# Wide attention with head columns on partitions and probabilities divided ahead; expert combination without GpSimd

## What was changed

The scores of the second sequence of a tile swap the two heads of a pair, so that `probs` holds the other head in each half; its value rows are swapped in the same way. The probabilities are divided by their sums in SBUF on VectorE, before they are transposed. In the value products the values become the stationary operand and the transposed probabilities the moving one, so that a product has a head's columns on partitions; ScalarE copies the two banks into `heads_t`. The division of the head outputs and their eight transposes are gone. The transposes of the probabilities, the values and the value products move from tile s-4 to tile s-5 of a step, the output product to s-6. In `sparse_experts` the GpSimd additions are gone: VectorE adds both results, and ScalarE scales both when the stage is not gated, else the second alone.

```diff
@@ wide_attention, sizes and stages
-        LAG = 5
+        LAG = 6
-            return s.minus(1), s.minus(3), s.minus(4), s.minus(5)
+            return s.minus(1), s.minus(3), s.minus(4), s.minus(5), s.minus(6)
@@ VectorE
-                    if d.inside(TILES):
-                        dve.wait_ge(inverted, d.at(1, 1))
-                        dve.wait_ge(headed, d.at(1, 1))
-                        if d.past(1):
-                            dve.wait_ge(ht_made, d.at(2, 0))
-                        for h2 in range(2):
-                            nc.vector.tensor_tensor(heads_out[:, :, h2], by_pair(o_bank[h2]),
-                                                    inverse[d.parity][:, :, h2].unsqueeze(2).to_broadcast([P, PAIRS, hd]), ALU.mult
-                                                    ).then_inc(normed, 1)
...
-                        nc.vector.reciprocal(inverse[c.parity][:], total_safe[:]).then_inc(inverted, 1)
+                        nc.vector.reciprocal(inverse[:], total_safe[:]).then_inc(inverted, 1)
+                        dve.wait_ge(inverted, c.at(1, 1))
+                        by_head = probs[c.parity][:].rearrange("p f h k -> p (f h) k")
+                        nc.vector.tensor_tensor(by_head, by_head,
+                                                inverse[:].rearrange("p f h -> p (f h)").unsqueeze(2).to_broadcast([P, HEADS, SEQ]),
+                                                ALU.mult).then_inc(normed, 1)
@@ ScalarE (the copies of v and probs_t follow, now of tile e)
-                            act.wait_ge(ht_made, d.at(2, 1 + n))
-                            nc.scalar.copy(heads_t[:, 4 * n:4 * n + 4].rearrange("p f t -> p (f t)"), t_bank[n][:]).then_inc(ht_taken, 1)
+                            if n == 0:
+                                act.wait_ge(headed, d.at(1, 1))
+                                if d.past(1):
+                                    act.wait_ge(made_y, d.at(1, 0))
+                            nc.scalar.copy(heads_t[:, :, half(n)], by_pair(o_bank[n])).then_inc(ht_taken, 1)
@@ TensorE
-                                    ins = nc.tensor.matmul(s_bank[h2][half(n), f * SEQ:(f + 1) * SEQ], rows[half(h2), f, at:at + SEQ],
+                                    ins = nc.tensor.matmul(s_bank[h2 ^ n][half(n), f * SEQ:(f + 1) * SEQ], rows[half(h2), f, at:at + SEQ],
                                                            keys[half(h2), f, at:at + SEQ], start=True, stop=True)
...
-                    if d.inside(TILES):
-                        pe.wait_ge(normed, d.at(2, 2))
+                    if e.inside(TILES):
+                        pe.wait_ge(normed, e.at(1, 1))
                         for n in range(2):
-                            pe.wait_ge(pt_taken, d.at(2, 1 + n))
                             if n == 0 and s.off % 2 == 1 and p.inside(TILES):
                                 pe.wait_ge(low_taken, halved_step(p).at(1, 1))
+                            if e.past(1):
+                                pe.wait_ge(pt_taken, e.at(2, -1 + n))
                             for g in range(4):
                                 ins = nc.tensor.transpose(t_bank[n][:, g * P:(g + 1) * P],
-                                                          heads_out[:, 4 * n + g].rearrange("p h d -> p (h d)"), w["ident"][:])
-                            ins.then_inc(ht_made, 1)
+                                                          probs[e.parity][:, 4 * n + g].rearrange("p h k -> p (h k)"), w["ident"][:])
+                            ins.then_inc(pt_made, 1)
...
-                            for h2 in range(2):
-                                at = half(n)
-                                ins = nc.tensor.matmul(p_bank[n][half(h2), :], ctx_m[c.off // 2 % slots][:, c.off % 2, at],
+                            for row in range(2):
+                                h2 = row ^ n
+                                ins = nc.tensor.matmul(p_bank[n][half(row), :], ctx_m[e.off // 2 % slots][:, e.off % 2, half(n)],
                                                        w["wide_wv"][:, h2 * 512:(h2 + 1) * 512], start=True, stop=True)
...
-                                    ins = nc.tensor.matmul(o_bank[h2][half(n), f * hd:(f + 1) * hd], probs_t[half(h2), f, half(n)],
-                                                           v[half(h2), n, f], start=True, stop=True)
+                                    rows = half(h2 ^ n)
+                                    ins = nc.tensor.matmul(o_bank[n][half(h2), f * SEQ:(f + 1) * SEQ], v[rows, n, f],
+                                                           probs_t[rows, f, half(n)], start=True, stop=True)
@@ sparse_experts, GpSimd
-                pool.wait_ge(y_taken, len(order))
-                for u in range(UNITS):
-                    pool.wait_ge(second_ready, u + 1)
-                    part = slice(u * UNIT, (u + 1) * UNIT)
-                    nc.gpsimd.tensor_tensor(core.x[:, part], core.x[:, part], y_in[:, 1, part], ALU.add).then_inc(second_added, 1)
@@ VectorE
-                    dve.wait_ge(second_added, u + 1)
-                    dve.wait_ge(y_landed[u], 2 * DMA_INC)
-                    for t in range(UNIT):
-                        at = u * UNIT + t
-                        ins = nc.vector.scalar_tensor_tensor(core.x[:, at], y_in[:, 0, at], weight[:, 0, at:at + 1], core.x[:, at],
-                                                             ALU.mult, ALU.add)
+                    part = slice(u * UNIT, (u + 1) * UNIT)
+                    dve.wait_ge(scaled, u + 1)
+                    if gated:
+                        for t in range(UNIT):
+                            at = u * UNIT + t
+                            ins = nc.vector.scalar_tensor_tensor(core.x[:, at], y_in[:, 0, at], weight[:, 0, at:at + 1], core.x[:, at],
+                                                                 ALU.mult, ALU.add)
+                        ins.then_inc(first_added, 1)
+                    else:
+                        nc.vector.tensor_tensor(core.x[:, part], core.x[:, part], y_in[:, 0, part], ALU.add).then_inc(first_added, 1)
+                    dve.wait_ge(first_added, u + 1)
+                    ins = nc.vector.tensor_tensor(core.x[:, part], core.x[:, part], y_in[:, 1, part], ALU.add)
                     ins.then_inc(added, 1)
@@ ScalarE
-                    for t in range(UNIT):
-                        at = u * UNIT + t
-                        ins = nc.scalar.activation(y_in[:, 1, at], y_in[:, 1, at], ACT.Copy, scale=weight[:, 1, at:at + 1])
-                    ins.then_inc(second_ready, 1)
+                    for k in range(1 if gated else 0, 2):
+                        for t in range(UNIT):
+                            at = u * UNIT + t
+                            ins = nc.scalar.activation(y_in[:, k, at], y_in[:, k, at], ACT.Copy, scale=weight[:, k, at:at + 1])
+                    ins.then_inc(scaled, 1)
```

More of the change, by code:

```diff
@@ L330, in wide_attention @@
         total, total_safe = sb("total", [P, PAIRS, 2]), sb("total_safe", [P, PAIRS, 2])
-        inverse = [sb(f"inverse{n}", [P, PAIRS, 2]) for n in range(2)]
+        inverse = sb("inverse", [P, PAIRS, 2])
         probs_t = sb("probs_t", [P, PAIRS, P])
-        heads_out = sb("heads_out", [P, PAIRS, 2, hd])
         heads_t = sb("heads_t", [P, PAIRS, P])
@@ L344, in wide_attention @@
         summed, safe, inverted = sem("summed"), sem("safe"), sem("inverted")
-        pt_made, pt_taken, headed, normed = sem("pt_made"), sem("pt_taken"), sem("headed"), sem("normed")
-        ht_made, ht_taken, made_y, added = sem("ht_made"), sem("ht_taken"), sem("made_y"), sem("added")
+        normed, pt_made, pt_taken, headed = sem("normed"), sem("pt_made"), sem("pt_taken"), sem("headed")
+        ht_taken, made_y, added = sem("ht_taken"), sem("made_y"), sem("added")
         settled, tile_stats = sem("settled"), sem("tile_stats")
@@ L394, in body @@
                 def body(s):
-                    p, b, c, d = stages(s)
+                    p, b, c, e, d = stages(s)
                     if s.off % 2 == 0 and s.inside(TILES):
@@ L505, in body @@
                         for n in range(2):
-                            act.wait_ge(ht_made, d.at(2, 1 + n))
-                            nc.scalar.copy(heads_t[:, 4 * n:4 * n + 4].rearrange("p f t -> p (f t)"), t_bank[n][:]).then_inc(ht_taken, 1)
-                    if c.inside(TILES):
-                        for n in range(2):
-                            act.wait_ge(v_made, c.at(2, 1 + n))
-                            if n == 0 and c.past(1):
-                                act.wait_ge(headed, c.at(1, 0))
+                            if n == 0:
[4 more added lines that the diff above has]
+                    if e.inside(TILES):
+                        for n in range(2):
+                            act.wait_ge(pt_made, e.at(2, 1 + n))
+                            if n == 0 and e.past(1):
+                                act.wait_ge(headed, e.at(1, 0))
```

(30 more changed lines are left out.)

## The program it belongs to

```python
def _L0_xattn_ref(queries, keys, values, ind_q, ind_k, ind_v, Wq, Wk, Wv, Wo):   # H, HD = 16, 64
    Q = (queries @ Wq).reshape(b, nq, H, HD).transpose(0, 2, 1, 3) * ind_q[:, None, :, None]
    K = (keys @ Wk).reshape(b, nk, H, HD).transpose(0, 2, 1, 3) * ind_k[:, None, :, None]
    V = (values @ Wv).reshape(b, nk, H, HD).transpose(0, 2, 1, 3) * ind_v[:, None, :, None]
    scores = jnp.einsum('bhqd,bhkd->bhqk', Q, K) / jnp.sqrt(jnp.float32(HD))
    attn = jax.nn.softmax(scores, axis=-1) * ind_k[:, None, None, :]
    denom = jnp.sum(attn, axis=-1, keepdims=True)
    attn = attn / jnp.where(denom == 0.0, 1.0, denom)
    out = jnp.einsum('bhqk,bhkd->bhqd', attn, V)
    return out.transpose(0, 2, 1, 3).reshape(b, nq, H * HD) @ Wo

# L2_ffn and L3_ffn: the two best of 8 experts per token, weighted (L3 adds a shared expert)
mixed_output = jnp.sum(topk_expert_outputs * topk_weights[..., None], axis=2)

x = x + _L0_xattn_ref(_layernorm(x), ctx_1024, ctx_1024, mask, mask, mask, Wq, Wk, Wv, Wo)
x = x + _L0_ffn_ref(_layernorm(x), ...)
...
x = x + _L2_ffn_ref(_layernorm(x), ...)
x = x + _L3_xattn_ref(_layernorm(x), ...)
x = x + _L3_ffn_ref(_layernorm(x), ...)
```

## Baseline

| what | before |
|---|---|
| median of 3 runs | 1789.89 us |
| profiled execution's own time | 1798.17 us |
| span of its profile | 1796.4 us |
| PE, DVE, ACT, POOL busy, share of the span | 76%, 58%, 50%, 38% |
| PE, DVE, ACT, POOL busy in 200 to 300 us (in wide attention) | 92.80, 61.88, 52.77, 25.87 us |
| granted TensorE clock, whole span and in 200 to 300 us | 0.884, 0.98 |

### Its profile

How to read it: one execution, slowest core, us unless ns; L and a number is a source line. 1 busy time by engine, 2 the same in 40 slices (tenths; PEclk the granted TensorE clock), 3 DMA queues, 4 the chain that set the end, 5 groups by cost and what they waited for, 6 DMA issues and landing times. The chain is left out here.

```text
span 1796.4 us, 44271 instructions
## 1 busy us (share of the span) xinstructions
PE 1366.8 (76%) x16960; PEld 1150.9 (64%) x16960; DVE 1049.1 (58%) x2531; ACT 904.7 (50%) x2002; POOL 680.4 (38%) x634
## 2 busy tenths in 40 slices
PE   4799898986899997996267764677762998478883
PEld 4677777765688886785145542676651877268882
DVE  5566565665334433897967777643327786753334
ACT  3455455542344543896634432454443886255654
POOL 2222222222000000332446651677763332167775
PEclk9999999996999998898568886799995998679997
DMA  8100000000000000330000001011122000111115
GB/s 282 46 17 17 17 13 14 9 2 1 0 1 1 1 1 12 96 127 2 1 21 16 12 1 48 29 50 49 44 76 76 17 18 1 47 36 52 53 52 163
DMA packets 49877, 68.35 MB, mean 38 GB/s; under 512 B 12464, under 2 KB 35632, under 8 KB 49200
## 3 DMA queue, kind: packets, MB, share of 16 engines
q1 hardware_dynamic: 40496, 47.16, 8.4%
q0 software_dynamic: 9216, 18.89, 3.5%
HBM read 50.29 MB, written 15.73 MB: 37 GB/s over the span
## 5 line engine op out<-in xcount | busy, mean ns | idle before, releaser
L1495 POOL DMA_INDIRECT moe_x_rows<-moe_rows,moe_source x144 | 153.2, 1064 | 51.6 <-issue 41.1
L404 POOL TENSOR_TENSOR wide_probs<-wide_probs,wide_key_mask 128x512 f32<-128x512 f32 x64 | 80.8, 1280 | 239.5 <-ACT wide_probs L526 239.5
L789 POOL TENSOR_TENSOR attn_col_bd<-attn_col_t,group_mask_sb 128x1024 f32<-128x1024 f32 x48 | 91.1, 1898 | 195.9 <-ACT attn_row_t L936 195.8
L1501 POOL DMA_INDIRECT moe_results<-moe_y_rows,moe_dest x144 | 144.7, 1005 | 45.5 <-issue 35.1
L1801 PE MATMUL bank<-moe_xb_t,moe_staged 128*128 128x128 f32 x1152 | 157.9, 281 | 0.0
L831 DVE TENSOR_REDUCE attn_top<-bank 128x8 f32<-128x512 f32 x192 | 121.1, 681 | 47.9 <-PE bank L995 47.9
L1801 PEld LDWEIGHTS bank<-moe_xb_t,moe_staged 128*128 128x128 f32 x1152 | 143.7, 196 | 0.5
L1812 PE MATMUL bank<-moe_staged,moe_hidden 128*128 128x128 f32 x864 | 121.8, 278 | 0.3 <-ACT moe_hidden L1711 0.3
L965 ACT ACTIVATE attn_probs<-attn_probs 128x1024 f32<-128x1024 f32 x96 | 96.3, 1050 | 46.7 <-DVE attn_probs L875 46.1
L875 DVE TENSOR_TENSOR attn_probs<-bank,attn_top 128x512 f32<-128x512 f32 x192 | 118.8, 681 | 0.0
L1620 DVE TENSOR_TENSOR moe_hidden<-bank,moe_gate 128x256 f32<-128x256 f32 x104 | 44.1, 424 | 117.9 <-ACT moe_gate L1705 116.1
(11 more groups left out here) (305 smaller groups left out, 3872.4 us busy)
## 6 DMA issues: line engine op xcount, KB each, us to landing
moe_hot<-moe_results SPq DMA_DIRECT2D x32, 256.0 KB, 5.6
attn_ctx<-in_ctx_t SPq DMA_DIRECT2D x48, 128.0 KB, 2.2
moe_pack_sb<-in_moe_pack SPq DMA_DIRECT2D x8, 578.0 KB, 3.9
moe_w_sb<-in_moe_w SPq DMA_DIRECT2D x2, 2048.0 KB, 11.0
moe_rows<-moe_xhat SPq DMA_DIRECT2D x16, 256.0 KB, 2.0
moe_pack_sb<-in_moe_pack SPq DMA_DIRECT2D x9, 384.0 KB, 4.3
moe_x_rows<-moe_rows,moe_source POOLq DMA_INDIRECT x144, 2.6
moe_results<-moe_y_rows,moe_dest POOLq DMA_INDIRECT x144, 2.3
```

The source lines that it names most:

```text
L404: nc.gpsimd.tensor_tensor(probs[b.parity][:, :, h2], probs[b.parity][:, :, h2], keys, ALU.mult).then_inc(masked, 1)
L789: nc.gpsimd.tensor_tensor(col_bd[:], col_t[u.parity][:].unsqueeze(1).to_broadcast(shape), w["group_mask"][:].unsqueeze(2).to_broadcast(sha ...
L1495: nc.gpsimd.indirect_dma_start(x_rows[s % GATHERS][:], None, rows, bass.IndirectOffsetOnAxis(ap=source[:, s:s + 1], axis=0)).then_inc(gath ...
L1501: nc.gpsimd.indirect_dma_start(results, bass.IndirectOffsetOnAxis(ap=dest[:, b:b + 1], axis=0), y_rows[b % GATHERS][:], None).then_inc(sca ...
```

## A guess before measuring

The prediction took TensorE to bound wide attention, before and after. From 1789.9 us it took 46 for wait and transposes, added 3 for the drain and took 2 for the combinations: about 1745 us, range 1729 to 1768.

## Measured

The edit saved 2.5% of the run time.

The kernel after takes 1745.71 us (median of 8 runs, 1740.08 to 1751.24) against 1790.27 us before (8 runs, 1786.68 to 1796.29): a ratio of 0.9748, 95% interval 0.9725 to 0.9772, or 44.6 us less. The profiled execution of after took 1743.88 us, with a span of 1741.7 us. The profiled execution of before was a long one, 8 us above its median, so the two spans lie 54.7 us apart; of the traces, therefore, only the stretches that the change touches are compared.

The account below looks back on a forecast made before the run.

Parts of the forecast that it names:

- TensorE sets the pace of wide attention: In wide attention, TensorE stands still in a step only where it waits for the division; removing wait and transposes saves 43 to 49 us.
- The saving per tile: Wide attention, per tile: 0.52 us of wait plus 1.02 us of transposes, 1.54 us; 49 us over 32 tiles.
- The wait for x_low: Wide attention, odd steps: 6.0 us of idle time stays, now ahead of the transposed probabilities, though VectorE reaches x_low earlier.
- One more pipeline stage: End of wide attention: the longer drain of the deeper pipeline gives back about 3 us.
- VectorE's new product: Wide attention: product over 128x1024 in SBUF takes 1.2 us; about 0.7 us of slack stays before the addition to x.
- The combination without GpSimd: Last combination: VectorE gets a 512-wide addition per unit but no GpSimd company, gaining 0 to 3 us; as little in moe2.
- The way to a slower kernel: 64x64 products lose overlap by writing one bank: some 2.2 us more per tile, 70 us, about 1815 us; chance of slower 0.05.

## Looking back

### Why the prediction was right

The time, 1745.7 us against 1745 us predicted, and the reason hold; two terms of the sum were off and cancelled, so that it came within 1 us is luck. A step is one turn of the pipeline, from the scores of a tile to those of the next; the drain is the time from the last scores to the last addition to x.

1. **TensorE sets the pace of wide attention, and a wait and eight transposes went.** This is the main cause of the gain. With the new wide attention alone the kernel took 1750.05 us, 40 of the 44.6 us. Wait and transposes both count: with all the old work, but the transposes of the head outputs moved behind the values so that in a steady step nothing waits for the division, the kernel took 1771.6 us, 19.5 us less than before; some 15 us of these are the wait, and 4 to 5 us come from cheaper places for the transposes in that order. The new wide attention, with eight transposes less per tile, brings the other 21.6 us. With the remaining transposes made twice the whole kernel took 1786.9 us: each repetition lengthened the step by 0.89 us, and the time from the transposes to the values by 0.86 us. Were another engine setting the pace, the repetitions would have been hidden.

2. **The saving per tile was put too high.** The prediction took 0.52 us of wait and 1.02 us of transposes from the place where these stood, 1.54 us, or 43 to 49 us in all. The steady steps went from 11.10 and 11.67 us by turns to 9.84 and 10.29 us, 1.32 us less on average. Measured from the first to the last score products, the stage went from 370.2 to 330.8 us: 39.4 us, 1.27 us per step. (The traces with one part of the change alone, the old wide attention in one and the new in the other, have 370.6 and 327.6 us; single stops make such a difference.) There were two sets of eight transposes in a step. The set ahead of the values took 1.02 us from start to start, the set ahead of the query projection 0.85 us, as in these rows of TensorE's timeline before:

```profile
237.19 1.09 PE L596 MATMUL bank<-ident_sb,wide_probs 128*128 128x128 f32 x8
238.03 0.36 PE L546 MATMUL bank<-wide_x_high,wide_wq_high 128*128 128x256 f32 x1
```

After the change the one set that is left stands ahead of the values and takes 1.03 us, so what went is the wait, 0.52 or 0.43 us by turns, and 0.85 us, some 1.32 us. The Trainium skill, "TensorEngine Tiling (Array Packing)", section "Key Properties", says that a change of the tiling mode drains TensorE. The dearer place is the one between a 64x64 and a 128x64 block, the cheaper one lies ahead of a 128x128 block like the transposes themselves; that agrees, though no run here isolates it.

3. **The wait for x_low was to stay, and did not.** x_low is a part of the input that VectorE makes for the query projection; TensorE waited for it ahead of the transposes in every other step. It was 6.0 us of idle time before. With the division gone from the head of VectorE's step, x_low is ready when the transposes want it: their idle time is 0.0 us in the trace after.

4. **One more pipeline stage was to cost 3 us; by an estimate it cost half of that.** The drain went from 26.8 to 24.0 us, but at another granted clock. These are the drains of the kernel before, of the old wide attention with the new combination, and of the kernel after (the last numbers: granted clock, DMA share, GB/s):

```profile
401.10:427.90 26.80, 21.40 (x246) 15.90 (x235) 9.89 (x21) 8.94 (x16) 2.49 (x2) 0.81 0.01 2
401.90:426.10 24.20, 18.80 (x247) 14.56 (x236) 9.86 (x20) 8.74 (x16) 2.50 (x2) 0.93 0.01 1
361.80:385.80 24.00, 20.49 (x316) 14.80 (x307) 9.82 (x19) 11.12 (x21) 3.55 (x2) 1.00 0.01 1
```

The first two run the same wide attention. In the first, TensorE stood 1.46 us twice for the division, and behind each wait the clock fell to its lower level (0.51 in 411.2 to 414.6 us, 0.50 in 421.4 to 428.0 us; 1.2 instead of 2.4 GHz). In the second, after the same waits, only the last output product ran at that level, in 3.65 us instead of the 2.02 us that it took in the kernel after; without this its drain would be 22.6 us, by an estimate from these numbers. So at full clock the longer pipeline costs some 1.4 us, and the gain of 2.8 us between the first and the third lies in the clock. The stage lost 39.4 + 2.8 = 42.2 us between these two traces (its last addition starts 42.1 us earlier), where the prediction had 46 - 3 = 43 us.

5. **VectorE's new product fits.** It was put at 1.2 us and took 1.25 us on average; about 0.7 us of slack was forecast ahead of the addition to x, and 1.06 us is there. With the product made twice, the steps stayed at 9.84 and 10.3 to 10.5 us, and the kernel took 1751.4 us, 5.6 us more (about 4 us by the ratios, not clear of noise) instead of the 39 us that a VectorE limit would have cost.

6. **The combination without GpSimd was put at about 2 us.** Alone it brought 3 us (1788.0 against 1791.1 us, interval 0.4 to 5 us). Before, VectorE's groups of four took up to 4.46 us beside GpSimd's additions and 1.12 us without. So VectorE could take on the 512-wide additions, at 0.69 us each, and end sooner. In `moe2`, the first of the two combinations, ScalarE scales both results now; its scalings and VectorE's work take the same 2.3 to 2.4 us per unit of four tiles, and the stretch takes 21.5 us instead of 24.2.

7. **The way to a slower kernel did not come.** Products from both halves of the rows now write one bank, and were feared to lose their overlap. The 64 instructions of the scores take 1.13 us before and after, and those of the value products 1.16 us. The Trainium skill, "TensorEngine Tiling (Array Packing)", section "Gotcha 1: PSUM Pressure", says that different row tiles cannot use one PSUM bank at the same time; by that rule both groups would have grown. The runs do not show it for these 64x64 products, and the measurement decides.

### What to carry to other kernels

Where one engine is full, separate the waits ahead of a block from the time of the block itself, and price the block at the place that stays empty, start to start with its neighbours: two equal blocks cost 1.02 and 0.85 us in one step here. A wait can be taken away by order alone; the new order was worth 19.5 us with no work saved, some 15 us of it by the wait; making a product come out in the layout that the next one needs saved the transposes as well. Work moved to an engine with slack is free in the steady steps, and shows where the pipeline empties and no other tile hides it. Before a difference of a few microseconds at the end of a stage is put down to the change, compare the granted clock: two drains of the same code lay 2.6 us apart here, one at 0.81 and one at 0.93.

### What the runs showed that was not expected

- GpSimd's additions in SBUF stretched VectorE's 128x128 instructions with two SBUF inputs: 4.46 us for four of them, 1.12 us alone. It goes both ways: with VectorE's product over 128x1024 made twice, two GpSimd products over 128x512, of which the first began beside it, took 3.07 us, and 2.53 us where the two did not meet. The Trainium skill, "GPSIMD Engine Reference", section "8. Key points", says that GpSimd shares its SBUF interfaces with VectorE and contends with VectorE's instructions of two SBUF inputs; both measurements agree.
- TensorE stands ahead of some score products with no releaser that the profile names, about 4 us at a time in the longest cases before and after: 10.1 us in all before, 8.9 us after, and 18.0 us in 13 stops with the transposes made twice. That edit therefore cost 41 us, of which only 28 us are the repetitions themselves (32 times 0.89 us) and 9.1 us these stops. The traces hold one more sign: in each stop of 3.6 to 5.2 us a transfer of 16 KB on the queue for instructions (q8) starts within 1.3 us of the beginning, and the next one starts 0.1 to 0.3 us after the end (after: a stop from 166.0 to 170.1 us, transfers from 167.2 and 170.3 us). So TensorE may have waited for its instructions; this was not tried.
